# Dealing a stack load over thirteen steps, and copying rows of maxima in one hop

## The edit

Two things are changed.

The load of the stacks of groups 2 and 3 is cut into its thirteen transfers (`stack_part`), and SP's program issues one of them in each of the steps 42 to 54 and 82 to 94 in place of all at 42 and at 82. Within a step a part stands behind the step's rows of maxima and context store, and ahead of its weight tiles, spills, fill and token tile. The zeros come last, as before.

The rows of maxima go straight from `nmr` into `qs` with four transfers of two rows (4 KB each) in place of one store to `sn`, a wait and two loads. For this DVE writes the columns of `nmt` in another order, and ACT waits for the landing in `qs` (rows of two units before) when it writes `nmr` again.

```diff
+            def stack_part(g, n, cols, landed):
+                if n == STACK_PARTS:
+                    sp.wait_ge(sz_out, 16)
+                    sp.dma_start(qs[g % 2][2 * KROWS:2 * KROWS + 2, :, :, :].bitcast(F32), sz).then_inc(landed, 16)
+                    return
+                b, e = n // 2 % 3, n % 2
+                rows = slice(KROWS * e + HD * b, KROWS * e + HD * b + HD)
+                if n < STACK_PARTS // 2:
+                    piece, base, into = (0, 0, 1)[b], 0, qs[g % 2][rows, :, e, cols]
+                else:
+                    piece, base, into = (0, 1, 0)[b], D, ks[g % 2][rows, :, cols]
+                src = sq[piece][base + 64 * g:base + 64 * g + 64, cols].rearrange("(s e d) n -> e d s n", s=2, e=2)
+                sp.dma_start(into.bitcast(F32), src[e]).then_inc(landed, 16)
...
                         sp.wait_ge(nr_ready, u + 1)
-                        sp.dma_start(sn[u], nmr[:, u % 2, :]).then_inc(nr_out[u % 2], 16)
-                        sp.wait_ge(nr_out[u % 2], 16 * (u // 2 + 1))
                         for e in range(2):
-                            sp.dma_start(qs[g % 2][2 * KROWS:2 * KROWS + 2, :, e, c * CH:(c + 1) * CH].bitcast(F32),
-                                         sn[u, 4 * e:4 * e + 4, :].rearrange("(a b) n -> a b n", a=2)).then_inc(nr_in[u % 4], 16)
+                            for n in range(2):
+                                rows2 = nmr[4 * e + 2 * n:4 * e + 2 * n + 2, u % 2, :]
+                                sp.dma_start(qs[g % 2][2 * KROWS:2 * KROWS + 2, n, e, c * CH:(c + 1) * CH].bitcast(F32), rows2).then_inc(nr_in[u % 4], 16)
...
-                        if u % NCH == NCH - 1 and g + 2 < NG:
-
-                            sp.wait_ge(av_done, UNIT_LAST[u] + 1)
-                            load_stack(g + 2, slice(0, T), stk_in[g % 2])
+                for g in range(2, NG):
+                    at = s - (UNIT_LAST[(g - 1) * NCH - 1] + 3)
+                    if at == 0:
+
+                        sp.wait_ge(av_done, UNIT_LAST[(g - 1) * NCH - 1] + 1)
+                    if 0 <= at <= STACK_PARTS:
+                        stack_part(g, at, slice(0, T), stk_in[g % 2])
...
                 if u >= 2:
-                    act.wait_ge(nr_out[u % 2], 16 * (u // 2))
+                    act.wait_ge(nr_in[(u - 2) % 4], 64 * ((u - 2) // 4 + 1))
...
-                dst = nmt[:, u % 2, :, :].rearrange("p r (e a s) -> p r e a s", e=2, a=2)
+                dst = nmt[:, u % 2, :, :].rearrange("p r (e s a) -> p r e a s", e=2, a=2)
...
-                    pe.wait_ge(nr_in[u % 4], 32 * (u // 4 + 1))
+                    pe.wait_ge(nr_in[u % 4], 64 * (u // 4 + 1))
```

More of the change, by code:

```diff
@@ L138 @@
 MAX_STEP = [-1 if AHEAD >= e else next(s for s in range(NS) if GIVEN[s][-1] >= e) for e in PIECE_END]
+STACK_PARTS = 12
 ORDER = [EXP_SL + i for i in range(NSH)] + list(range(EXP_SL))
@@ L452, in block_program @@
         nr_ready = sem("nr_ready")
-        nr_out = [sem(f"nr_out{i}") for i in range(2)]
         nr_in = [sem(f"nr_in{i}") for i in range(4)]
@@ L658, in step, with load_stack @@
                 sp.dma_start(sx[:, bass.ds(t, 1), :], xn[:, bass.ds(t, 1), :]).then_inc(sx_out, 16)
[L660 to L669, removed]
+            def stack_part(g, n, cols, landed):
+                if n == STACK_PARTS:
                     sp.wait_ge(sz_out, 16)
                     sp.dma_start(qs[g % 2][2 * KROWS:2 * KROWS + 2, :, :, :].bitcast(F32), sz).then_inc(landed, 16)
+                    return
[7 more added lines that the diff above has]
+                sp.dma_start(into.bitcast(F32), src[e]).then_inc(landed, 16)
+            def load_stack(g, cols, landed):
+                for n in range(STACK_PARTS):
+                    stack_part(g, n, cols, landed)
             def early():
@@ L794, in _ @@
             for i in range(4):
-                sp.wait_ge(nr_in[i], 32 * NU // 4)
+                sp.wait_ge(nr_in[i], 64 * NU // 4)
             sp.wait_ge(hb_fill, 16 * (HROWS // (8 * P)))
```

## The program it belongs to

```python
# token attention: heads of one token attend to each other
A = jnp.einsum('blhd,blgd->blhg', q, k)
A = jax.nn.softmax(jnp.where(causal, A, -jnp.inf), axis=-1)
out = jnp.einsum('blhg,blgd->blhd', A, v)
# layer: causal attention over 2048 tokens, then router and experts
scores = jnp.einsum('bqhd,bkhd->bhqk', q, k) * HEAD_DIM ** (-0.5)
scores = jnp.where(causal[None, None], scores, jnp.finfo(scores.dtype).min)
attn = jax.nn.softmax(scores, axis=-1)
ctx = jnp.einsum('bhqk,bkhd->bqhd', attn, v)
x = x + ctx @ wo
routed = jnp.einsum('eth,te->th', y, combine)
# whole
x = x + token_attention(xn) + layer(xn)
```

## Where the time went without the edit

| what | us |
|---|---|
| median of 3 runs | 984.35 |
| the three runs | 982.09, 984.35, 991.09 |
| the profiled execution, its own time | 986.73 |
| its span, first to last instruction | 984.9 |
| TensorE busy | 857.3 |
| VectorE busy | 663.0 |
| GpSimd busy | 542.2 |
| ScalarE busy | 476.1 |

### Profiler output for the unedited kernel

One profiled execution on the slowest core, in us unless ns is written; L12 is line 12 of the kernel. 1 busy time (PEld: TensorE's weight loads), 2 busy tenths in 40 slices (PEclk: granted clock), 3 DMA queues, 4 the chain that ended last, 5 costly groups with the idle time before them and its releaser, 6 DMA issues.

```text
span 984.9 us, 16295 instructions
## 1 busy us (share of the span) xinstructions
PE 857.3 (87%) x5081; PEld 556.1 (56%) x5081; DVE 663.0 (67%) x1306; ACT 476.1 (48%) x781; POOL 542.2 (55%) x609
## 2 busy tenths in 40 slices
PE   4799489999999959989949898989999999999992
PEld 3577344454444434545424453545567888888882
DVE  7668299888878837888738794947533655566544
ACT  3445200555565535555525665665654534266650
POOL 7967360277757665867818678766212413334432
PEclk9899777999999979999979999999998998999997
DMA  6255998225254964332974322103259921233327
GB/s 216 97 201 197 211 151 98 68 58 132 83 152 103 130 168 113 91 98 80 158 143 119 95 70 71 65 18 109 103 200 238 244 59 44 74 89 103 101 64 256
DMA packets 97594, 119.97 MB, mean 122 GB/s; under 512 B 15399, under 2 KB 78954, under 8 KB 96362
## 3 DMA queue, kind: packets, MB, share of 16 engines
q1 hardware_dynamic: 94110, 110.58, 44.8%
q0 software_dynamic: 3408, 8.43, 2.5%
HBM read 57.92 MB, written 61.97 MB: 122 GB/s over the span
## 4 chain that ended last, share of the span: by engine, by line
PE 42%; issue 26%; POOL 20%; DVE 5%; DMA 4%; ACT 2%; SPq 1%; POOLq 0%; ACTq 0%; DVEq 0%
POOL qkp L911 7%; PE mx L1719 5%; PE st L1813 4%; PE o L1827 4%; POOL avp L948 3%; POOL avp L930 2%; DVE mxp L1360 2%; PE pg L1907 2%; POOL mraw L969 1%; PE pu L1896 1%; PE pg L1908 1%; PE pg L1909 1%; PE pg L1659 1%; PE pg L1661 1%; PE pg L1660 1%
## 5 line engine op out<-in xcount | busy, mean ns | idle before, releaser
L1360 DVE TENSOR_REDUCE mxp<-mx 128x1 f32<-128x512 f32 (+3 forms) x576 | 351.6, 654 | 128.7 <-PE mx L1719 94.7
L1149 ACT ACTIVATE pt<-st 128x1024 f32<-128x1024 f32 (+3 forms) x320 | 275.2, 893 | 175.5 <-PE st L1813 94.4
L1813 PE MATMUL st<-qs,ks 128*128 128x512 f32 (+3 forms) x640 | 210.6, 407 | 52.0 <-ACT pt L1149 37.5
L1719 PE MATMUL mx<-ks,qs 128*128 128x512 f32 (+3 forms) x640 | 249.4, 439 | 4.9 <-DVE mxp L1360 2.7
L1719 PEld LDWEIGHTS mx<-ks,qs 128*128 128x128 f32 x640 | 125.2, 203 | 132.3 <-DVE mxp L1360 104.4
L1813 PEld LDWEIGHTS st<-qs,ks 128*128 128x128 f32 x640 | 119.0, 198 | 83.9 <-ACT pt L1149 51.9
L1827 PE MATMUL o<-pt,v 128*17 128x512 f32 (+3 forms) x1280 | 150.3, 542 | 0.0
L911 POOL TENSOR_TENSOR qkp<-ain 128x256 f32<-128x256 f32 (+1 forms) x64 | 97.3, 1552 | 45.6 <-DMA ain<-sa 45.5
L930 POOL TENSOR_TENSOR avp<-aexp,ain 128x256 f32<-128x256 f32 (+1 forms) x64 | 79.9, 1280 | 73.2 <-ACT aexp L1186 73.2
L948 POOL TENSOR_TENSOR avp<-avp 128x128 f32<-128x128 f32 (+2 forms) x144 | 92.8, 676 | 0.0
L1036 POOL DMA_INDIRECT yrows<-xin,rows x39 | 38.3, 981 | 72.0 <-ACT xin L1238 72.0
(11 more groups left out here) (257 smaller groups left out, 1615.2 us busy)
## 6 DMA issues: line engine op xcount, KB each, us to landing
hrows<-pad SPq DMA_DIRECT2D x17, 1032.0 KB, 9.0
mraw<-wmoe SPq DMA_DIRECT2D x17, 384.0 KB, 3.9
wsp<-mhi SPq DMA_DIRECT2D x17, 384.0 KB, 6.3
wsp<-mraw SPq DMA_DIRECT2D x17, 384.0 KB, 6.3
sa<-asb SPq DMA_DIRECT2D x16, 384.0 KB, 3.1
ain<-sa SPq DMA_DIRECT2D x16, 384.0 KB, 3.3
rows<-hrows SPq DMA_DIRECT2D x39, 129.0 KB, 2.2
qs<-sq SPq DMA_DIRECT2D x18, 256.0 KB
```

The costliest lines, as they stand in the source:

```text
L1149: act.activation(pt[:, s % 2, pr, :, off:CH], st[pr][:, :, off:CH], ACT.Exp).then_inc(exped, 1)
L1360: dve.tensor_reduce(mxp[:, u % 2, r, pairs[0]:pairs[-1] + 1, e, k0 // CH], mx[BANK_AT["piece", i] % 3][:, 0:w * len(pairs)].rearrange("p ( ...
L1719: last = pe.matmul(bank[:, n * w:(n + 1) * w], qs[g % 2][:, pair, e, q0:q0 + P], ks[g % 2][:, pair, k0:k0 + w], start=True, stop=not diagonal)
L1813: last = pe.matmul(st[pr][:, e, off:CH], ks[g % 2][:, pr, kb * P:(kb + 1) * P], qs[g % 2][:, pr, e, c * CH + off:(c + 1) * CH], start=True ...
```

## Timing with the edit

Change in run time: -2.7%.

The median fell from 984.65 us (four runs beside the changed kernel, 982.09 to 991.09) to 958.62 us (four runs, 955.02 to 959.98): a ratio of 0.9727, 95% interval 0.9678 to 0.9776. The profiled execution took 959.28 us; its span is 957.5 us, at a mean granted clock of 0.959. Lines of the code stand 6 to 9 further down than before; the zeros are now L665.

The account below looks back on a forecast made before the run. TensorE was taken as the busiest engine, stopped twice by transfers queued behind the stack batch. Gains of 8.3 + 15.7 + 1.0 = 25.0 us off the profiled 986.73 gave 961.7, said as 962 us; range 952 to 982.

Parts of the forecast that it names:

- The two stops and their cause: Steps 49 to 50 and step 92: engines wait because SyncE waits for a rows hop queued behind twelve stack transfers.
- A: Stop at steps 49 and 50, where ScalarE waits 14.5 us for a weight tile; removing it moves what follows 13.5 us ahead.
- Stop B: Step 92, TensorE waits 12.9 us for unit 10's rows; its removal and a shorter weight tile wait bring 15.7 us.
- Unit 12's 1.0 us: TensorE's third, small wait, for unit 12's rows of maxima; the change was to gain this 1.0 us.
- What is late next at A: End of step 58: the stack is whole at 376.8 but wanted at 371.6, so TensorE stops 5.2 us.
- The queue's sum: From 334.1: ten parts 22.0 us, wide tiles 17.0 and 3.7 more, 42.7 us in all, one after another.
- Full overlap: Rival, chance 0.2: wide tiles run beside the parts, queue only 25.7 us, no stop at step 58; gain 30.2 us, 956.5.
- the slower mix: Rival, chance 0.2 with the hidden case: parts and wide tiles together take 25% longer than summed; gain 5 us, 982.
- the slower case: Rival, chance 0.08: the gain is eaten if the queue takes 30% longer; at 45% the kernel takes 1001 us.
- Gain of A: 13.5 us from the stop at steps 49 and 50, cut to 8.3 us by TensorE's 5.2 us stop at step 58.
- The sum: Whole kernel: 8.3 + 15.7 + 1.0 = 25.0 us gained, passed whole to the end.

Follow-up runs that it names:

- again: The unedited changed kernel, profiled and timed once more on another chip: median 963.15 us, ratio 0.9789 to the kernel before.
- chip (b): The other chip on which the unedited changed kernel was timed once more: 963.15 us, against 983.11 us for the kernel before on that chip.

## Review

### Why the prediction was right or wrong

*The two stops and their cause: right, some sizes off.* SyncE's wait for a hop behind the batch held the tiles back. Without it token tile 6 left at 332.57 (334.1 was said), the weight tile reached ScalarE at 340.8 (341.0), the 14.5 us became 2.8 (1 to 2 was said), and GpSimd's two long waits for token tiles 6 and 11 became 1.9 and 0.6, where 5 to 10 were said. GpSimd's 7.6 us are a new wait, for token tile 7 behind the burst, which the prediction did not have. The rows of unit 6 left behind one part, not two. The experiments add what the prediction left open, the weight of each half. At A the dealing does nearly all: the table alone could not tell this, but ScalarE's wait at step 49 was 12.0 us with one hop alone and 2.7 with the dealt stack alone. At B both halves are needed.

*Stop B: right, a little low.* 102.7 - 85.2 = 17.5 us, and 17.4 again, against 15.7. The rows passed, and the weight tile's 4.4 us became 1.8. The prediction left 2.2 of them; its own terms, 494.2 + 1.8 + 1.4 + 2.2 + 3.3 = 502.9 against 502.2, leave 0.7. Group 3's first piece ran at 517.49 without a wait. Unit 12's 1.0 us for its rows became 0.4.

*What is late next at A: wrong in what is late, and too high in the term.* "What is late next: the stack itself" left out the weight tile of step 53. Its bytes were in the sum, its due time was not: it stood behind the second fill, parts 10 and 11 and token tile 7, and ScalarE waited 7.1 us (4.6 again) for it, ahead of exponentials that TensorE needs. TensorE's own stop for the zeros was 1.8 us (1.3 again) in place of 5.2. Two moved fills end both waits, as do parts that leave earlier, and a later split ends only one of them.

*The queue's sum: too long.* From 332.57 to the zeros' landing at 371.5 are 38.9 us where 42.7 were said; with group 2 dealt later, 42.8 for 50.8. That is 9 and 16% less. Part of it can be the rates, which come from short stretches. In the trace of before parts alone moved 125 GB/s from 480 to 496, and wide tiles alone between 208 and 325 GB/s in 4 us from 512 to 520. Even by 125 and 325 the sums are 39.3 and 46.7, so the first measurement needs no overlap of parts and wide tiles and the second is still 8% less: some overlap is likely, but no run shows it by itself. Full overlap, 25.7 us, is not what was seen, and the slower mix with the slower case behind it fell: in both measurements the mix was faster than the sum of its pieces. The 119 GB/s of the earlier trace rows lie 14% above the 104 that the prediction quotes from the Trainium skill, so the trace agrees with it in kind, and the sum rightly went by the trace.

*Gain of A: 8.3 said; 3.1 in the first profile and 10.7 in the second.* The cost of a stop at step 58 is not its length alone. In the first profile TensorE was idle for 1.78 and 2.54 us within 5 us, was busy 5.96 of the 10 us from 370 to 380, and the granted clock was 0.67 in this stretch and the next. In the second the weight tile was there 3 us sooner to begin with. That the clock made the rest of the difference is read from two executions; no run changed the clock by itself.

*The sum: 25.0 us, measured 26.0 between medians.* Its parts agree less well than the total. Of the 27.4 us between the two spans, A gave 3.1, B 17.5, and 6.8 lie before tile 5 and after tile 13, where the sum had 1.0. A was short by 5 and the rest over by 6, and the rest moves that much between kernels anyway. So the closeness of the total is in part luck, and on chip (b) the medians differ by 20.0 us and not 26.0.

### What to carry to other kernels

Where one engine issues everything into one queue in order, look at what stands ahead of the tiles that are due first: bulk transfers that are narrow, fills with no due time, and above all a transfer for which the issuing engine itself waits. Spread the bulk, start it while the queue is dry, move what has no due time out of the way, and give every tile in the stretch its due time in the sum, the next weight tile as well as the bulk. A small transfer that makes two hops is cheap in a light queue and dear in a full one.

### What the runs showed of the hardware that was not expected

**Behind a long queue an issue itself can take long.** One issue of a part took 13.40 us (at 342.13 in the changed kernel) where most single ones take 0.4 to 0.5; the DMA engines were busy throughout (share 1.09 from 342 to 356 us). It cost nothing there, as the next tile to be issued waited for GpSimd; at B with two parts per step, 4.49 us of it stood ahead of a weight tile.

**Narrow and wide transfers in one queue finish sooner than their separate times add up to,** by 9 and 16% here, or 1 and 8% by the highest rates that the trace of before shows for each alone. The Trainium skill, DMA: Bandwidth & Descriptors, section "Queues, rings and completion order", says that a DMA engine takes descriptors in ring order, but that one without a barrier may finish before an earlier one. The two sums would fit that, and no run here looks at single descriptors.

**A stop of a few us can have an aftermath.** TensorE's rows before and after the stop of step 58 in the changed kernel's first profile, eight products of one kind each:

```profile
364.81 1.05 PE L1836 MATMUL o<-pt,v 128*17 128x512 f32 x8
...
379.95 1.91 PE L1836 MATMUL o<-pt,v 128*17 128x512 f32 x8
```

The second took 1.8 times as long: the lower of TensorE's two levels, 1.2 in place of 2.4 GHz (the granted clock was 1.00 from 364 to 368 us and 0.50 from 379.5 to 382.5). Over the six runs of the changed kernel on chip (b) the time goes with the mean granted clock, from 953.40 and 957.05 us at 0.962 to 967.19 at 0.953, a spread of two thirds of the gain on that chip. A stop lowers that mean too, as the rows above show, so this does not say which of the two leads.
